# Half-sized first loads with their own semaphore, and a halved last normalisation in an attention and convolution kernel

### What is the reference?

```python
def attention(x, mask, Wq, Wo):              # x (16, 512, 1024), NH = 8, dk = 64
    q = transpose(x, (0, 2, 1)) @ Wq.T
    qh = heads(q)
    scores = scale * einsum('bhqd,bhkd->bhqk', qh, qh)
    logits = (scores * cmask + (1.0 - cmask) * NEG) * rmask
    ctx = einsum('bhqk,bhkd->bhqd', softmax(logits), qh)
    return transpose(merge(ctx) @ Wo.T, (0, 2, 1))

def conv(x, w, b):                           # w = cond[:, None, :], depthwise, causal
    return conv_general_dilated(x, w, ...) + b

x = x + attention(x, cond, Wq, Wo)
x = x + conv(x, cond, b)
```

### What does the change do?

The start loads the 128 columns of wq that the first pair needs and the first half of x, both on a new semaphore `s_begin`; then the second half of x and the mask on `s_x`, and the other columns of wq and wo on `s_const`. TensorE's first half projection waits for `s_begin` alone, the second for `s_x`, and `s_const` is waited for after the work of the first head. At the end the last pair's reciprocals and multiply are made in two halves; the first half raises `s_half`, on which output items 0 and 2 (the first halves of chunks 0 and 1) may run, then items 1, 3, 4, 5, 6, 7. The store of chunk 0 waits for one addition more than before, since item 1 is now the third.

```diff
--- before.py
+++ after.py
@@ -65,12 +65,13 @@
 
 
 HEAD_START = [("max", q, 0) for q in range(KT)] + [("vt",), ("mt",)]
+END_ORDER = (0, 2, 1, 3, 4, 5, 6, 7)
 PHASES = {
     "start": {"pair": [("proj", 0), ("proj", 1)], "head": HEAD_START},
     "first": batch_items(True, False),
     "mid": batch_items(False, False),
     "last": batch_items(False, True),
-    "end": {"out": [("out", o) for o in range(2 * DT)]},
+    "end": {"out": [("out", o) for o in END_ORDER]},
 }
 PER_BATCH = sum(len(x) for x in PHASES["mid"].values())
 assert PER_BATCH % 2 == 0
@@ -224,6 +225,8 @@
         misc = ps("misc", [P, 2, T])
 
         s_const = sem("s_const")
+        s_begin = sem("s_begin")
+        s_half = sem("s_half")
         s_ident = sem("s_ident")
         s_x = sem("s_x")
         s_mask8 = sem("s_mask8")
@@ -363,17 +366,21 @@
                     sp.wait_ge(s_xo_out[m % 2], b * 32 + 16 * (m // 2) + 16)
                 sp.dma_start(xo[:, m % 2, :], x_v[b][:, m, :]).then_inc(s_xo_in[m % 2], 16)
 
-            def store_xo(b, m):
-                sp.wait_ge(s_xo, b * 2 * DT + 2 * m + 2)
+            def store_xo(b, m, more=0):
+                sp.wait_ge(s_xo, b * 2 * DT + 2 * m + 2 + more)
                 sp.dma_start(x1[:, m * P:(m + 1) * P, b, :].rearrange("g p n -> p g n"),
                              xo[:, m % 2, :].rearrange("p (g n) -> p g n", n=TH)).then_inc(s_xo_out[m % 2], 16)
 
             def start():
                 for s in s_xo_out:
                     sp.sem_inc(s, 16)
-                sp.dma_start(wq[:], wqT.rearrange("(k p) e -> p k e", p=P)).then_inc(s_const, 16)
-                load_x(0, None)
+                wq_v = wqT.rearrange("(k p) e -> p k e", p=P)
+                sp.dma_start(wq[:, :, 0:P], wq_v[:, :, 0:P]).then_inc(s_begin, 16)
+                sp.dma_start(xb[:, :, half(0)], x_v[0][:, :, half(0)]).then_inc(s_begin, 16)
+                sp.dma_start(xb[:, :, half(1)], x_v[0][:, :, half(1)]).then_inc(s_x, 16)
+                sp.dma_start(mask[:], cond_v[0].to_broadcast([P, T])).then_inc(s_x, 16)
                 load_mask8(0, None)
+                sp.dma_start(wq[:, :, P:D], wq_v[:, :, P:D]).then_inc(s_const, 16)
                 sp.dma_start(wo[:], woT.rearrange("(k p) e -> p k e", p=P)).then_inc(s_const, 16)
                 operands(0, 0)
                 operands2(0, 0, 0, None)
@@ -418,7 +425,7 @@
                 for row in ROWS:
                     sp.dma_start(pre.braw[row:row + 1], bias.rearrange("(o t) -> o t", o=1)).then_inc(pre.s_bias, 16)
                 load_slabs(sp, x1, 0, pre.xin[:], pre.s_in[0])
-                store_xo(B - 1, 0)
+                store_xo(B - 1, 0, 1)
                 load_xo(B - 1, 2, True)
                 store_xo(B - 1, 1)
                 load_xo(B - 1, 3, True)
@@ -442,7 +449,9 @@
                 out, full = take(phase, b, step, ("proj", h))
                 out = out[:, 0:HALF]
                 nb, np_ = (b, p) if phase == "start" else next_pair(b, p)
-                if h == 0 and np_ == 0:
+                if phase == "start":
+                    pe.wait_ge(*((s_begin, 32) if h == 0 else (s_x, 32)))
+                elif h == 0 and np_ == 0:
                     pe.wait_ge(s_x, 32 * nb + 32)
                 for k in range(DT):
                     last = pe.matmul(out, wq[:, k, np_ * P:(np_ + 1) * P], xb[:, k, half(h)],
@@ -477,7 +486,9 @@
                 out, full = take(phase, b, step, item)
                 out = out[:, 0:HALF]
                 m, h = item[1] // 2, item[1] % 2
-                if item[1] == 0:
+                if phase == "end" and item[1] == 0:
+                    pe.wait_ge(s_half, 1)
+                elif item[1] == (1 if phase == "end" else 0):
                     pe.wait_ge(s_cnorm, PAIRS * (prev_b + 1))
                 for k in range(PAIRS):
                     last = pe.matmul(out, wo[:, k, m * P:(m + 1) * P], ct[:, k, half(h)],
@@ -530,11 +541,11 @@
                         out_project(phase, b, step, item, b - 1)
 
             def start():
-                pe.wait_ge(s_const, 32)
+                do("start", 0, 0, "pair", PHASES["start"]["pair"], None)
                 pe.wait_ge(s_ident, 3)
                 pe.wait_ge(s_ones, 4)
-                do("start", 0, 0, "pair", PHASES["start"]["pair"], None)
                 do("start", 0, 0, "head", PHASES["start"]["head"], (0, 0, 0))
+                pe.wait_ge(s_const, 32)
 
             def batch(phase, b):
                 for p in range(PAIRS):
@@ -766,7 +777,7 @@
                 dve.wait_ge(s_rden, KT * (j + 1))
                 dve.tensor_tensor(ct[:, p, :], ca[:, p % 2, :], den[:, p % 2, :], ALU.mult).then_inc(s_cnorm, 1)
 
-            def residual(phase, b, step, item, prev_b):
+            def residual(phase, b, step, item, prev_b, done):
                 k, n = bank(phase, b, step, item)
                 m, h = item[1] // 2, item[1] % 2
                 if h == 0:
@@ -774,7 +785,7 @@
                 dve.wait_ge(bank_full[k], n + 1)
                 o = xo[:, m % 2, half(h)]
                 dve.tensor_tensor(o, misc[:, k, 0:HALF], o, ALU.add).then_inc(s_xo, 1)
-                dve.wait_ge(s_xo, prev_b * 2 * DT + item[1] + 1)
+                dve.wait_ge(s_xo, prev_b * 2 * DT + done)
                 dve.sem_inc(bank_free[k], 1)
 
             def do(phase, b, p, step, items, nxt):
@@ -784,7 +795,7 @@
                     elif item[0] == "mt":
                         max_rows(phase, b, step, item, nxt)
                     elif item[0] == "out":
-                        residual(phase, b, step, item, b - 1)
+                        residual(phase, b, step, item, b - 1, item[1] + 1)
 
             def start():
                 constants()
@@ -845,13 +856,16 @@
                 dve.tensor_tensor(pre.brow[one, :], pre.brest[one], upper(pre.brest[one]), ALU.subtract).then_inc(pre.s_brow, 1)
 
             def end():
-                for part in range(KT):
-                    reciprocals(B - 1, PAIRS - 1, part)
-                normalise(B - 1, PAIRS - 1)
+                p = PAIRS - 1
+                for h, done in enumerate((s_half, s_cnorm)):
+                    for part in range(h * KT // 2, (h + 1) * KT // 2):
+                        reciprocals(B - 1, p, part)
+                    dve.wait_ge(s_rden, KT * pair(B - 1, p) + (h + 1) * KT // 2)
+                    dve.tensor_tensor(ct[:, p, half(h)], ca[:, p % 2, half(h)], den[:, p % 2, half(h)], ALU.mult).then_inc(done, 1)
                 for n, item in enumerate(PHASES["end"]["out"]):
                     if n == 0:
                         tap_table()
-                    residual("end", B - 1, "out", item, B - 1)
+                    residual("end", B - 1, "out", item, B - 1, n + 1)
                     if n == 0:
                         tap_triangles()
                     elif n < 5:
```

### Where does the old version spend its time?

One profiled execution on the slowest core, in us unless ns is written; L12 is line 12 of the kernel. 1 busy time (PEld: TensorE's weight loads), 2 busy tenths in 40 slices (PEclk: granted clock), 3 DMA queues, 4 the chain that ended last, 5 costly groups with the idle time before them and its releaser, 6 DMA issues. The chain is left out here.

```text
span 4301.1 us, 56950 instructions
## 1 busy us (share of the span) xinstructions
PE 4142.9 (96%) x18688; PEld 2980.0 (69%) x18688; DVE 2495.5 (58%) x2259; ACT 2850.6 (66%) x3905; POOL 2603.5 (61%) x1044
## 2 busy tenths in 40 slices
PE   6999999999999999999999999999999999999799
PEld 4776767667676766767676776767677676767598
DVE  4664655556465555645555565556556565656576
ACT  3775767667576766757676675767667575766465
POOL 3775756667575766757576675757667575766300
PEclk8999999999999999999999999999999999999899
DMA  3322333232233323223332323333332332332488
GB/s 98 84 69 59 89 84 91 62 93 70 61 87 84 94 62 91 70 67 81 84 94 69 89 65 75 80 78 94 74 84 69 75 82 72 94 74 59 128 281 269
DMA packets 285135, 385.34 MB, mean 90 GB/s; under 512 B 148915, under 2 KB 216115, under 8 KB 284726
## 3 DMA queue, kind: packets, MB, share of 16 engines
q1 hardware_dynamic: 284854, 381.57, 34.8%
HBM read 112.28 MB, written 67.11 MB: 42 GB/s over the span
## 5 line engine op out<-in xcount | busy, mean ns | idle before, releaser
L687 POOL TENSOR_TENSOR plo<-p,phi 128x1024 fp32r<-128x1024 f32 x1024 | 2598.1, 2549 | 1415.4 <-ACT phi L617 1403.3
L731 DVE TENSOR_REDUCE mrow<-misc 128x1 f32<-128x1024 f32 x1024 | 1214.2, 1217 | 1077.1 <-PE misc L461 1073.4
L615 ACT ACTIVATE p<-sc 128x512 f32<-128x512 f32 x2048 | 1110.7, 594 | 850.4 <-PE sc L498 616.2
L511 PE MATMUL pv<-phi,val 128*128 128x512 f32 x4096 | 1137.4, 399 | 42.3 <-issue 42.3
L617 ACT ACTIVATE phi<-p 128x1024 fp32r<-128x1024 f32 x1024 | 1086.3, 1061 | 32.5
L511 PEld LDWEIGHTS pv<-phi,val 128*128 128x128 f32 x4096 | 766.9, 188 | 252.2 <-issue 76.7
L497 PE MATMUL sc<-quer,keys 128*128 128x512 f32 x2048 | 916.7, 448 | 23.0 <-issue 17.4
L498 PE MATMUL sc<-quer,keys 96*128 96x512 f32 x2048 | 809.9, 395 | 0.0
L515 PE MATMUL pv<-plo,val 128*128 128x512 f32 x2048 | 648.7, 397 | 0.7 <-POOL plo L687 0.7
L461 PE MATMUL misc<-quer,keys 128*128 128x512 f32 x2048 | 599.7, 400 | 23.5 <-DMA keys<-lo 11.7
L497 PEld LDWEIGHTS sc<-quer,keys 128*128 128x128 f32 x2048 | 386.5, 189 | 200.2 <-issue 74.8
(11 more groups left out here) (66 smaller groups left out, 2647.4 us busy)
## 6 DMA issues: line engine op xcount, KB each, us to landing
keys<-hi SPq DMA_DIRECT2D x256, 256.0 KB, 3.2
quer<-mhi SPq DMA_DIRECT2D x256, 256.0 KB, 4.4
xb<-x SPq DMA_DIRECT2D x16, 2048.0 KB, 8.9
keys<-lo SPq DMA_DIRECT2D x128, 256.0 KB, 4.9
quer<-mlo SPq DMA_DIRECT2D x128, 256.0 KB, 3.8
xo<-x SPq DMA_DIRECT2D x64, 512.0 KB, 4.0
x<-xo SPq DMA_DIRECT2D x64, 512.0 KB, 5.0
xin<-x SPq DMA_DIRECT2D x16, 2048.0 KB, 13.4
```

What stands on the lines that cost most here:

```text
L511: pe.matmul(pv[:, half(h)], val[:, i, t, part, :], phi[:, t % NPHI, half(h)], start=(t == 0 and part == 0), stop=False)
L615: act.activation(p32[:, t % NP32, half(h)], sc[:, h, :], ACT.Exp, scale=SCALE).then_inc(s_p32, 1)
L687: pool.tensor_tensor(plo[:, t % NPLO, :], p32[:, t % NP32, :], phi[:, t % NPHI, :].bitcast(F32), ALU.subtract).then_inc(s_plo, 1)
L731: reduced = dve.tensor_reduce(mrow[:, q:q + 1], misc[:, k, :], AX.X, ALU.max)
```

### How fast was the old version?

| | us |
|---|---|
| time, median of 3 runs | 4304.22 (4303.06 to 4305.17) |
| the profiled execution, its time / its span | 4302.81 / 4301.1 |
| TensorE busy | 4142.9 (96%) |
| loads of wq / x / mask issued at | 0.96 / 1.47 / 2.01 |
| first projection matmul | 15.60 |
| last projection half of the start read by ScalarE | 25.63 |
| reciprocals of the last pair begin | 4022.24 |
| first output item of the end begins on TensorE | 4030.28 |
| residual additions of the end begin at | 4036.63, 4042.01, 4044.44, 4046.87, 4051.57, 4054.00, 4060.66, 4061.50 |
| convolution: first instruction / first matmul | 4067.46 / 4071.92 |

### What was expected?

Two serial stretches were taken to bound the gain, TensorE's idle start and the end of attention, with the batch loop untouched: 8.0 + 1.4 = 9.4 us, and 4304.2 - 9.4 = 4294.8 us, range 4291.5 to 4298.3.

### Did it help?

Run time stayed within half a per cent, down by 0.25%.

| | before | changed |
|---|---|---|
| time, median of 12 runs each, us | 4304.9 (4303.06 to 4308.24) | 4293.47 (4289.74 to 4297.3) |
| ratio to before, 95% interval | | 0.9975 (0.9968 to 0.9983) |
| the profiled execution, time / span | 4302.81 / 4301.1 | 4289.74 / 4288.0 |

The changed kernel is faster by 0.25%, some 11 us. The profiled execution of the changed kernel is the fastest of its twelve, so its span, 13.1 us shorter, overstates the change by about 2 us.

A forecast was written before the change was run, and what follows sets the result against it.

The forecast's parts named there:

- a win of 8.0 us at the start: Kernel start: TensorE's first projection begins at 7.6 instead of 15.6 us, no longer waiting for the output weights.
- 1.4 us at the end: End of attention: of TensorE's 3.9 us earlier start, 1.4 us arrives; chunk 0's store moves from 4042.72 to about 4041.35.
- the narrower rows: First loads at the start: 0.6 us, an estimate, added to the 7.0 us landing for the weight load's narrower rows.
- The condition on the second half: Start: x's second half and the mask (2,816 KB) in by about 12, while the first half projection runs 6.4 us.
- the step that VectorE holds it: End: VectorE makes all reciprocals and the tap table before the first residual (first addition), near 4032.8.

### Why was the prediction right, and where its terms were off?

The prediction was 4294.8 us, from a win of 8.0 us at the start, where the first loads land earlier, and 1.4 us at the end, where TensorE begins earlier. Measured were 4293.47 us, faster by about 11 us (ratio 0.9975, 0.9968 to 0.9983). Both wins are there; the one at the start was taken too small, and the one at the end depends on something that the prediction did not count.

**The main cause is the start.** With the change at the start alone the kernel took 4297.21 us beside 4305.8 for the kernel before in that session (ratio 0.9983, 0.9973 to 0.9993). TensorE had stood idle until 15.60 us, when the last of four queued loads landed; it needed 1,280 of the 4,612 KB in the queue for its first half projection. In the three profiles with the narrow loads the first matmul comes at 6.92, 7.73 and 6.64 us, and the whole start (to the first scores matmul) ends at 42.84, 44.05 and 43.57 us, against 52.49 and 52.01 with the old start: 8.8 us between the means. With whole loads and only the wait for the output weights moved, the first matmul came at 13.05 us: that wait was 2.55 us of it. The other 6.1 us come from smaller first loads and from waiting for them alone; as x had landed at 11.7 us in that run and the mask at 13.05, some 1.4 of the 6.1 us is the wait for the mask, by an estimate from that profile.

**The step that was mis-sized: the narrower rows.** The prediction took 7.0 us for the landing, from the rate between two landings of before, and added 0.6 us for the rows of 128 columns (512 bytes). No row and no run stands behind the 0.6. The three landings are 6.64, 6.92 and 7.73 us, with mean 7.1: a price of 0.6 does not show, though a spread of 1.1 us leaves room for a smaller one. The narrow load had itself landed by 3.9 us (0.96 + 2.9), so its price would fall in the first 6 us. These are the first stretches (columns: stretch, length, busy time of PE, PEld, DVE, ACT and POOL, granted clock, DMA share, GB/s), before and then changed:

```profile
0.00:6.00 6.00, 0.00 (x0) 0.00 (x0) 3.83 (x3) 1.28 (x1) 4.77 (x18) 1.00 0.61 203
6.00:11.00 5.00, 0.00 (x0) 0.00 (x0) 2.51 (x4) 0.00 (x0) 0.00 (x0) 1.00 1.01 390
```

```profile
0.00:6.00 6.00, 0.00 (x0) 0.00 (x0) 3.83 (x3) 1.28 (x1) 4.76 (x18) 1.00 0.60 215
6.00:11.00 5.00, 4.08 (x5) 1.85 (x6) 2.51 (x4) 0.00 (x0) 0.00 (x0) 1.00 1.02 383
```

In the first 6 us the queue moved 215 GB/s with the narrow load and 203 without it; behind it, in 6 to 11 us, it moved 383 and 390. The Trainium skill ("DMA: Bandwidth & Descriptors", Specifications) gives 512 bytes as the least size of a transfer at line rate; this case agrees at that size, with the load of 256 KB in such rows landing 2.9 us after its issue and no fewer bytes moved in the first 6 us. The first matmul moved by 8.6 us between the means (15.70 to 7.10), where 8.0 was predicted.

The changed kernel's own profile shows 9.65 us for the start, more than the 8.68 us by which its first matmul moved. The other 0.97 us goes with TensorE's clock and not with the change. From the first matmul to the first scores matmul the six profiles took 35.92 to 36.93 us, in the same order as the moment at which the weight loads shorten from 0.34 to 0.19 us, 4.15 to 6.08 us after the first matmul. The changed kernel has the shortest of both, 35.92 and 4.15 us; the kernel before has 36.89 and 5.97. Both starts show early and late shortening (4.15, 5.0 and 6.1 us with the narrow loads, 4.4, 4.9 and 6.0 with whole ones). The first short weight load of the changed kernel:

```profile
11.07 0.19 PEld L457 LDWEIGHTS misc<-xb,wq 128*128 128x128 f32 x1 [0.24 <-issue]
```

The condition on the second half held: the second half of x and the mask landed by about 11.1 us (2.55 + 8.5), while the first half projection was read by ScalarE only at 12.56.

**The end: the right path, and a size that depends on the clock.** The prediction said that of 3.9 us by which TensorE begins earlier, only 1.4 arrive, since VectorE's own work holds the first addition and chunk 0 is complete one addition later. Counted from the start of the last reciprocals, the first addition moved from 14.39 to 10.99 us, 3.40 sooner; the triangles keep their place behind it; and then one placing of taps and one addition (2.43 us) stand ahead of the store that were not there: 3.40 - 2.43 = 0.97 us, which is what the store moved (20.48 to 19.51). From that store to the convolution's first instruction the kernel takes 24.74 us before and 24.46 after, and 24.6 to 25.0 in the other four profiles, so the store of chunk 0 sets the end. With the items in natural order and all else of the change kept, the store left 16.35 us after the reciprocals began and the end took 40.98 us instead of 43.97, or instead of 43.61 in the profile with only the end changed, whose clock rose at the same point. So the order 0, 2, 1 costs about 2.4 us: item 2 need not fill a gap, as the second multiply ended 3.9 us after TensorE had begun item 0, which took it at least 4.7.

**What that term left out is when TensorE's clock rises.** TensorE is idle for 6.4 or 10.2 us ahead of the first item of the end, and its granted clock is 0.50 (1.2 GHz) when that item begins. The stretches of the kernel before, and of the one with only the waits of the start moved:

```profile
4030.30:4035.40 5.10, 5.10 (x6) 2.13 (x7) 2.03 (x1) 0.00 (x0) 0.00 (x0) 0.50 0.20 64
4035.60:4060.40 24.80, 24.80 (x59) 10.73 (x57) 20.33 (x30) 0.00 (x0) 0.00 (x0) 1.00 0.51 105
```

```profile
4028.80:4034.80 6.00, 5.98 (x7) 2.49 (x8) 2.07 (x1) 0.00 (x0) 0.00 (x0) 0.50 0.18 59
```

And those of the changed kernel, and of the one with only the end changed:

```profile
4015.50:4021.40 5.90, 5.89 (x7) 2.51 (x8) 5.87 (x6) 0.00 (x0) 0.00 (x0) 0.50 0.87 276
```

```profile
4027.80:4031.10 3.30, 3.28 (x4) 1.49 (x5) 3.27 (x5) 0.00 (x0) 0.00 (x0) 0.52 1.10 348
```

In the first two the rise came 5.3 and 6.1 us after the first weight load of the item, and 3.3 us after it in the profile with only the start changed; in the other two it came after 6.1 and 3.4 us. The Trainium skill ("TensorE: Matmul & The Clock Gate", What's actually happening) says that the point of the rise differs between runs of one kernel; the same instructions of the end agree, with 3.3, 5.3 and 6.1 us. With the old end those three give 44.00, 45.22 and 45.86 us. With the halved end and its order 0, 2, 1 a rise after 3.4 us gave 43.61 and one after 6.1 us 43.97. So the change at the end is worth 0.4 us with an early rise (44.00 to 43.61) and 1.9 us with a late one (45.86 to 43.97), from one profile at each point. That the predicted 1.4 lies between, and near the 1.25 of the two profiles compared first, is partly luck. The reason can be read in the first addition: with the old end it waited for TensorE in all three profiles, with the halved end and an early rise it had no idle time before it, as VectorE's second half and tap table are then the later, and it came 10.25 us after the reciprocals began. The prediction put it at 10.6 us for that reason. In the changed kernel's profile, with a late rise, it came at 10.99 us and had waited 0.65 us for TensorE; there the step that VectorE holds it was wrong. The total cannot show so little: with the end alone changed the ratio was 0.9996 (0.9986 to 1.0005).

**What belongs to no part of the change.** The profile of the changed kernel is 13.1 us shorter than that of before, but 1.34 us of it lie in the batches and 0.86 in the convolution, whose code is the same, and 0.97 in the early clock of its start. In six profiles the batches took 3968.41, 3969.75, 3971.40, 3971.55, 3971.62 and 3972.29 us, with no order by start or end; the changed kernel's profile has the shortest. Start and end by their means give 8.8 + 1.2 = 10.0 us, and the ratio's interval (7.3 to 13.8 us) holds that. The remaining 1.4 us to the difference of the medians stay within the spread and are given no cause.

### What carries over to other kernels?

Where an engine waits at the start, add up the bytes that stand in the queue ahead of what its first instruction needs; each load lands later by that sum at the queue's rate (here 2,048 KB took 5.2 us), so the slice needed first goes first, with a semaphore of its own. Where work is reordered to fill a gap, follow the reordered item to the store and reload behind it: here the head start of 3.4 us lost 2.4 by making the store wait for one addition more. An effect of 1 us in 4300 is read from the stretch between two marks in several traces, not from the total, and a stretch that begins with an idle TensorE needs the moment of its clock's rise beside it.

### What did the runs show of the hardware?

- The same loads of the start landed at 6.64, 6.92 and 7.73 us in three profiles, a spread of 1.1 us in a stage that the prediction treated as fixed; the old start's four loads landed at 15.60 and 15.79.
- At the start of the kernel the stretches show a granted clock of 1.00, but the weight loads change their length on the way. The timeline of TensorE's weight loads in the kernel before:

```profile
20.88 0.34 PEld L448 LDWEIGHTS misc<-xb,wq 128*128 128x128 f32 x1 [0.52 <-issue]
21.57 0.19 PEld L448 LDWEIGHTS misc<-xb,wq 128*128 128x128 f32 x1 [0.35 <-issue]
```

At the end of attention the same two lengths go with 0.50 and 1.00 (1.2 and 2.4 GHz). So at the start the length of a weight load tells the clock better than the clock column. The rest of the start is longer the later they shorten: 35.92 us where they did so 4.15 us after the first matmul, 36.93 us where it was 6.08.
